# Edge gathers that read their indices in place, split over two steps

## The edit

Each edge gather reads its index column straight from the lists `src_i` and `gdst_i`, and the copies into `eidx` and the semaphore on them are gone. In the middle step of an iteration GpSimd issues gathers 0 to 2 of the next iteration, and in the following step gather 3. The edge rows' variance and power (`etr`, `er`) are now kept in tiles that have a row of four for each iteration, in place of two copies a step; ScalarE reads its scale from there by an address computed from the iteration, and VectorE reads the rows at the end.

```diff
-        est, emv, etr, er, erm = sb([P, 4, 6]), sb([P, 4, 2]), sb([P, 4]), sb([P, 4]), sb([P, 4])
+        est, emv, erm = sb([P, 4, 6]), sb([P, 4, 2]), sb([P, 4])
+        etr, er = sb([P, M_ITERS, 4]), sb([P, M_ITERS, 4])
...
+        er_f = er[:].rearrange("p i t -> p (i t)")
...
-                V.tensor_tensor(msig[:], er_d[:], etr_d[:], ALU.mult)
-                V.tensor_tensor(varb[:], etr_d[:], epsl[:], ALU.mult).then_inc(elist_s, 1)
+                V.tensor_tensor(by_unit(msig), er[:, :, 2:4], etr[:, :, 2:4], ALU.mult)
+                V.tensor_tensor(by_unit(varb), etr[:, :, 2:4], by_unit(epsl), ALU.mult).then_inc(elist_s, 1)
...
                     A.activation(eg[:, j, :], eg[:, j, :], ACT.Identity, bias=erm[:, j:j + 1],
-                                 scale=er[:, j:j + 1]).then_inc(eh_s, 1)
+                                 scale=er_f[:, bass.ds(4 * i + j, 1)]).then_inc(eh_s, 1)
...
-            def gather_edges(i):
+            def gather_edges(i, t0, t1):
                 at_least(pool, et_pe, 4 * i)
-                G.tensor_copy(eidx[i % 2][:, 0:2], src_i[:, 2 * i:2 * i + 2])
-                G.tensor_copy(eidx[i % 2][:, 2:4], gdst_i[:, 2 * i:2 * i + 2]).then_inc(eidx_s, 1)
-                pool.wait_ge(eidx_s, i + 1)
                 pool.nop(nofuse=True)
-                for t in range(4):
+                for t in range(t0, t1):
+                    side, c = (src_i, gdst_i)[t // 2], 2 * i + t % 2
                     G.indirect_dma_start(eg[:, t, :], None, x[:, :],
-                                         bass.IndirectOffsetOnAxis(ap=eidx[i % 2][:, t:t + 1], axis=0)).then_inc(egl, 16)
+                                         bass.IndirectOffsetOnAxis(ap=side[:, c:c + 1], axis=0)).then_inc(egl, 16)
...
-                G.tensor_copy(etr_d[:, 2 * i:2 * i + 2], etr[:, 2:4])
-                G.tensor_copy(er_d[:, 2 * i:2 * i + 2], er[:, 2:4])
-                G.tensor_tensor(erm[:], emn[:], er[:], ALU.mult).then_inc(er_s, 1)
+                G.tensor_tensor(erm[:], emn[:], er[:, i, :], ALU.mult).then_inc(er_s, 1)
...
-                step(t + 1, gaps={"R": (lambda: gather_edges(i + 1)) if i + 1 < M_ITERS else nothing,
+                step(t + 1, gaps={"R": following(gather_edges, 0, 3),
                                   "r3": now(edge_prod, 0)})
-                step(t + 2, gaps={"r1": now(edge_prod, 1), "R": before(fill_rows)})
+                step(t + 2, gaps={"r1": now(edge_prod, 1), "R": seq(following(gather_edges, 3, 4), before(fill_rows))})
```

More of the change, by code:

```diff
@@ L119, in gnn_ffn_kernel @@
         eg = sb([P, 4, D])
-        est, emv, etr, er, erm = sb([P, 4, 6]), sb([P, 4, 2]), sb([P, 4]), sb([P, 4]), sb([P, 4])
+        est, emv, erm = sb([P, 4, 6]), sb([P, 4, 2]), sb([P, 4])
+        etr, er = sb([P, M_ITERS, 4]), sb([P, M_ITERS, 4])
         emn = sb([P, 4])
-        er_d, etr_d, msig, varw, varb, epsl, eps2 = (sb([P, ETILES]) for _ in range(7))
+        er_f = er[:].rearrange("p i t -> p (i t)")
+        msig, varw, varb, epsl, eps2 = (sb([P, ETILES]) for _ in range(5))
         hT = sb([P, 2, KC, ROWS])
@@ L133, in gnn_ffn_kernel @@
         aC = [hT[:, 1], wq_sb[:, :, 0:ROWS]]
-        eidx = two([P, 4], I32)
         TP, FB, SMQ, SMZ, EB = [ps(), ps()], [ps(), ps()], ps(), ps(), [ps(), ps()]
@@ L158, in gnn_ffn_kernel @@
         y_s, aC_s, o_pe = sem("y_s"), [sem("aC0_s"), sem("aC1_s")], sem("o_pe")
-        eidx_s = sem("eidx_s")
         block = es.enter_context(nc.Block())
@@ L291, in node_lists, with by_unit @@
                 V.tensor_tensor(sct_i[:, 0:NCOL], node_i[:], iota_n[:], ALU.add).then_inc(lists_s, 1)
+            def by_unit(t):
+                return t[:].rearrange("p (i t) -> p i t", t=2)
             def edge_rows():
@@ L865, in edge_scale @@
                 G.tensor_scalar(emn[:], emv[:, :, 0], -1.0, 0.0, ALU.mult, ALU.add)
-                G.tensor_scalar(etr[:], emv[:, :, 1], 1.0, EPS, ALU.mult, ALU.add).then_inc(etr_s, 1)
+                G.tensor_scalar(etr[:, i, :], emv[:, :, 1], 1.0, EPS, ALU.mult, ALU.add).then_inc(etr_s, 1)
                 pool.wait_ge(etr_s, 2 * i + 1)
-                G.tensor_tensor(er[:], etr[:], neghalf[:, 0:4], ALU.pow).then_inc(etr_s, 1)
+                G.tensor_tensor(er[:, i, :], etr[:, i, :], neghalf[:, 0:4], ALU.pow).then_inc(etr_s, 1)
                 pool.wait_ge(etr_s, 2 * i + 2)
-                G.tensor_copy(etr_d[:, 2 * i:2 * i + 2], etr[:, 2:4])
-                G.tensor_copy(er_d[:, 2 * i:2 * i + 2], er[:, 2:4])
-                G.tensor_tensor(erm[:], emn[:], er[:], ALU.mult).then_inc(er_s, 1)
+                G.tensor_tensor(erm[:], emn[:], er[:, i, :], ALU.mult).then_inc(er_s, 1)
             def edge_prod(i, m):
@@ L899, in m_body @@
                 before = lambda f, *a: (lambda: f(i - 1, *a)) if i > 0 else nothing
+                following = lambda f, *a: (lambda: f(i + 1, *a)) if i + 1 < M_ITERS else nothing
                 seq = lambda *fs: lambda: [f() for f in fs]
@@ L903, in m_body @@
                               "R": seq(now(edge_scale), (lambda: mark_ranks(6, ETILES)) if i == 0 else nothing)})
-                step(t + 1, gaps={"R": (lambda: gather_edges(i + 1)) if i + 1 < M_ITERS else nothing,
+                step(t + 1, gaps={"R": following(gather_edges, 0, 3),
                                   "r3": now(edge_prod, 0)})
-                step(t + 2, gaps={"r1": now(edge_prod, 1), "R": before(fill_rows)})
+                step(t + 2, gaps={"r1": now(edge_prod, 1), "R": seq(following(gather_edges, 3, 4), before(fill_rows))})
             pool.wait_ge(lists_s, 1)
-            gather_edges(0)
+            gather_edges(0, 0, 4)
             mark_ranks(0, 6)
```

## The computation

```python
h = layernorm(x)                               # no gain, no bias
q, k, v = h @ Wq, h @ Wk, h @ Wv               # 8 heads of 64
e = (k[src] * q[dst]).sum(-1) / sqrt(64)       # per edge and head
attn = softmax of e over the edges of one dst
a = segment_sum(attn * v[src], dst)
x1 = layernorm(h + a @ Wo) * ln1_g + ln1_b
g  = layernorm(x1 + relu(x1 @ W1 + b1) @ W2 + b2) * ln2_g + ln2_b
x  = x + g
out = x + bitlinear(int8(relu(bitlinear(layernorm(x), w_up))), w_down)
```

## Where the time went without the edit

| what | before |
|---|---|
| median of 3 runs | 764.0 us (763.35 to 766.27) |
| the profiled execution's own time | 764.46 us |
| its span | 762.7 us |
| mean granted TensorE clock | 0.908 |
| TensorE matmul busy | 607.8 us (80%) |
| VectorE busy | 608.8 us (80%) |
| GpSimd busy | 543.4 us (71%) |
| ScalarE busy | 433.6 us (57%) |
| edge gathers (L858), 40 | 42.5 us busy on GpSimd, mean 1061 ns |
| index copies (L853, L854), one pair | 0.20 and 0.20 us |
| ScalarE's quantisation (L622) waiting for GpSimd's scales (L809) | 77.8 us, 25 times |
| chain of work that ended last | TensorE 36%, VectorE 22%, issue 18%, GpSimd 13% |

### Its profile

One profiled execution on the slowest core, in us unless ns is written; L12 is line 12 of the kernel. 1 busy time (PEld: TensorE's weight loads), 2 busy tenths in 40 slices (PEclk: granted clock), 3 DMA queues, 4 the chain that ended last, 5 costly groups with the idle time before them and its releaser, 6 DMA issues.

```text
span 762.7 us, 11825 instructions
## 1 busy us (share of the span) xinstructions
PE 607.8 (80%) x3218; PEld 438.5 (57%) x3218; DVE 608.8 (80%) x1615; ACT 433.6 (57%) x803; POOL 543.4 (71%) x704
## 2 busy tenths in 40 slices
PE   0094999898987987987987987998758999999631
PEld 0073777676765765865775765776535555555420
DVE  3404589999798798798798798799988999999861
ACT  0020658576485585584584574676745767676630
POOL 3775577887678778778778778778767777777631
PEclk9996999999799798898997997999968999999655
DMA  6503211213113123123123122113223343323111
GB/s 125 169 2 88 83 55 48 93 55 111 56 55 111 55 68 99 58 90 99 55 80 110 56 72 92 55 55 111 92 87 122 98 139 101 137 102 111 41 43 49
DMA packets 35676, 63.47 MB, mean 83 GB/s; under 512 B 15321, under 2 KB 20441, under 8 KB 35584
## 3 DMA queue, kind: packets, MB, share of 16 engines
q0 software_dynamic: 17280, 51.97, 21.6%
q1 hardware_dynamic: 18344, 10.95, 5.0%
HBM read 37.09 MB, written 21.06 MB: 76 GB/s over the span
## 4 chain that ended last, share of the span: by engine, by line
PE 36%; DVE 22%; issue 18%; POOL 13%; ACT 6%; DMA 3%; SPq 1%; DVEq 1%; POOLq 0%; ACTq 0%
PE bank L1075 13%; PE bank L1115 5%; POOL sb L858 4%; PE bank L998 3%; PE bank L980 3%; PE bank L1093 3%; PE bank L1018 3%; DVE sb L423 3%; POOL out_dram L832 2%; DVE sb L360 2%; DVE sb L370 2%; PE bank L1106 2%; ACT sb L629 2%; ACT sb L622 2%; POOL sb L798 2%
## 5 line engine op out<-in xcount | busy, mean ns | idle before, releaser
L1075 PE MATMUL bank<-sb 128*128 128x256 f32 x640 | 157.5, 403 | 0.7 <-ACT sb L689 0.7
L1075 PEld LDWEIGHTS bank<-sb 128*128 128x128 f32 x640 | 127.0, 203 | 20.9 <-ACT sb L689 0.9
L823 POOL DMA_INDIRECT sb<-in_x_dram,sb x80 | 88.5, 1107 | 28.8 <-issue 26.3
L832 POOL DMA_INDIRECT out_dram<-sb x80 | 83.1, 1039 | 33.3 <-issue 22.7
L622 ACT ACTIVATE sb<-sb 128x512 int16<-128x512 f32 x80 | 60.6, 806 | 77.8 <-POOL sb L809 77.8
L793 POOL TENSOR_TENSOR sb<-sb 128x1024 f32<-128x1024 f32 x40 | 95.3, 2383 | 8.2 <-DVE sb L360 8.2
L644 ACT ACTIVATE sb<-bank,sb 128x256 f32<-128x256 f32 x160 | 76.9, 561 | 19.4 <-PE bank L980 19.1
L998 PE MATMUL bank<-sb 128*96 128x256 f32 x320 | 83.3, 406 | 0.8 <-issue 0.8
L798 POOL TENSOR_TENSOR sb<-sb 128x6 f32<-128x6 f32 x41 | 56.4, 1376 | 32.4 <-DVE sb L391 31.3
L1093 PE MATMUL bank<-sb 128*128 128x256 f32 x320 | 76.5, 393 | 0.8 <-ACT sb L716 0.8
L423 DVE SCALAR_TENSOR_TENSOR sb<-bank,sb 128x512 f32<-128x512 f32 x80 | 55.9, 739 | 26.3 <-PE bank L1007 26.2
(11 more groups left out here) (184 smaller groups left out, 1265.4 us busy)
## 6 DMA issues: line engine op xcount, KB each, us to landing
sb<-sb SPq DMA_DIRECT2D x10, 512.0 KB, 3.2
sb<-in_x_dram,sb POOLq DMA_INDIRECT x120, 3.7
out_dram<-sb POOLq DMA_INDIRECT x80, 3.0
sb<-in_L_gnn_Wk_dram SPq DMA_DIRECT2D x1, 1024.0 KB, 7.1
sb<-in_L_gnn_Wq_dram SPq DMA_DIRECT2D x1, 1024.0 KB, 9.4
sb<-in_L_gnn_Wv_dram SPq DMA_DIRECT2D x1, 1024.0 KB, 8.0
sb<-in_L_gnn_Wo_dram SPq DMA_DIRECT2D x1, 1024.0 KB, 5.2
sb<-in_dst_dram SPq DMA_DIRECT2D x1, 390.6 KB
```

The source lines that it names most:

```text
L823: G.indirect_dma_start(xin[par][:, j, :], None, x[:, :], bass.IndirectOffsetOnAxis(ap=rows_i[:, 2 * u + j:2 * u + j + 1], axis=0)).then_in ...
L832: G.indirect_dma_start(out[:, :], bass.IndirectOffsetOnAxis(ap=sct_i[:, 2 * u + j:2 * u + j + 1], axis=0), res[par][:, j, :], None, bounds ...
L1075: last = T.matmul(EB[m % 2][:, side * ROWS:(side + 1) * ROWS], w[:, k, m * P:(m + 1) * P], hT[:, side, k, :], start=(k == 0), stop=(k == K ...
```

## Forecast, written ahead of the run

A GpSimd queue was taken to bound the kernel where the change acts; six iterations at 4 us (2.1 us plus about half of 3.9 us) give 24 us, two earlier ones about 2: 764 - 26 = 738 us, range 724 to 752.

## Timing with the edit

Run time went down by 2.6%.

The kernel after took 743.9 us (median of 4 runs, 742.52 to 745.18) against 764.4 us before (763.35 to 766.27): a ratio of 0.974, with a 95% interval of 0.9709 to 0.9771, so 20.5 us less. The profiled executions spanned 743.3 and 762.7 us.

The account below looks back on a forecast made before the run.

Parts of the forecast that it names:

- The main cause: Middle step of an edge iteration: GpSimd's queue of index copies and four gathers delays the powers that quantisation and L955 need.
- the first term: Ahead of the middle step's powers: 0.84 us of copies and wait plus about 1.25 us of one gather, about 2.1 us sooner.
- The step on the clock: After L955's stall: if about 0.7 us of idle leaves TensorE's clock up, up to 3.9 us more an iteration, about half counted.
- The given-back step: Following step: the moved fourth gather stands ahead of its powers, 1.25 us, turning part of the 3.9 us into a quantisation wait.
- the two earlier iterations: Two edge iterations before the six that show the stall and low clock: about 2 us gained in all.
- The power copies off the path: The dropped copies of the edge rows' powers were said to be off the path.

## Review

### Why the prediction was right, and where it was not

The prediction said that the middle step of an edge iteration waits for GpSimd. Index copies and four gathers stand there ahead of the powers which the quantisation on ScalarE, and behind it a transpose on TensorE (L955), need. Shortening that queue would make the kernel 26 us faster, 738 us (724 to 752 us). It measured 743.9 us against 764.4, 20.5 us faster.

**The main cause is right, and shown.** What made the kernel faster is the shorter queue of GpSimd ahead of the powers. It went from 6.42 to 3.84 us, and TensorE's wait before L955 from 2.78 to 0.24 us. When 2.7 us of unrelated power operations were put back into the changed kernel at that place, the wait came back (2.85 us) and the time went to 763.2 us, where it had been before the change.

**The size of the first term was off.** It counted 2.1 us an iteration: 0.84 us of copies and their wait, 1.25 us of a gather. 2.58 us left the queue, because one gather that had taken 1.44 us takes 0.96 us once no copies stand ahead of it. Counted from one L955 to the next, the intervals into the middle step lost 16.6 us over the six iterations, where 12.6 us were counted. What made that gather slow was not tested. It began 0.1 us after VectorE had begun an operation on 8x512 elements (0.68 us).

**The step on the clock was half right.** The prediction hoped that with a wait of about 0.7 us the clock would stay up, worth up to 3.9 us an iteration, and counted half. The wait became 0.24 us or less, and the clock still fell to 0.50 in five of the six middle steps; only once did it stay, and that interval gained 3.99 us. In the other five the low stretch shrank from about 10.2 to 6.8 us. Together this gave 8.6 us over six iterations, 1.4 us each, where 1.9 us were counted. In one of the five the clock fell 3.7 us after L955 began, behind a wait of 0.24 us there and of 1.26 us for ScalarE's copy of the transposed rows. The second of these the change left as long as it was.

**The given-back step named the wrong loss.** It said that the moved gather would make the following step wait for its own quantisation. With one gather moved no such wait exists: L955 starts there without one. It does appear, 1.2 to 1.7 us long in five of the six iterations, when two gathers are moved. What was lost instead is mostly time at the low clock elsewhere. Twice it fell behind a wait for VectorE at the end of the interval into an iteration's first step (2.23 and 2.42 us, 1.9 us before), and these intervals took 1.9 and 2.7 us more than before, 1.7 us of each in matmuls at 1.2 GHz. And once it fell in the last edge iteration, which gathers nothing: 2.9 us more. These 7.5 us were not in the sum, and they are more than the 5.9 us by which the forecast of 738 us was too low.

**That the sum came so near is in part luck.** The intervals into the middle step gave 4.0 us more than counted and the two earlier iterations 0.8 us more (2.8 against 2). The clock in the middle steps gave about 3 us less, and 8.2 us were lost in places that the sum did not have: 2.9 us in the last edge iteration and 5.3 us in the six intervals into a first step.

**The power copies off the path are worth nothing,** as said: with only that part of the change the kernel took 763.7 us, a ratio of 0.9997 (0.998 to 1.0014).

**What the prediction took for granted, that the parts add up, is wrong.** With the direct indices alone the kernel took 745.9 us, with the later fourth gather alone 749.6 us: 18.6 and 14.9 us less, of which the whole keeps 20.5. Either part alone takes about 1.3 us from the queue in each of six iterations and also shortens the stretch at the low clock in most of them (together 8.7 us off the intervals behind the middle step's L955 in both cases, and 8.6 us with the whole). Against the direct indices alone the whole change adds only 5.7 us in the intervals into the middle step. It loses 2.9 us of that in the last iteration, where the clock fell with the whole change and not with the direct indices alone, 1.7 us in the intervals into the first steps, and 0.9 us ahead of the six iterations.

The Trainium skill, page "TensorE: Matmul & The Clock Gate", section "HAM oscillation — how this bites in real kernels", tells of waits between groups of matmuls that bring the clock down each time anew. The traces agree: each stretch at 0.50 that was looked at lies behind such a wait, the one above behind 0.24 and 1.26 us. What decides between two stretches that look alike stays open. The last edge iteration has the same wait of 1.37 us at the same place before and after, and the clock fell only after.

### What to carry to other kernels

Look for work that stands in an in-order queue ahead of a short operation for which the bound engine waits, and take it out or move it: here 1.3 us an iteration were worth 16 us over six, about half of it because TensorE's clock then stayed low for less time. Do not add up such parts from single trials: the clock's share came whole with either part and only once with both. The place to which GpSimd's work is moved matters as much as what it leaves: one gather behind the powers in the same step cost 13 us against the same gather one step later.

### What the runs showed of the hardware

With one gather put behind the powers of the same step, a VectorE operation on 128x2 elements took 3.14 us instead of 0.17 us, and one on 32x256 elements 3.66 us instead of 0.83, while GpSimd ran a product and a large addition on end behind that gather. Neither instruction shows a wait in the profile; only its length tells.

The gain from a shorter TensorE wait is not proportional. With about 1.4 us of 2.7 us left, the stretch at 0.50 was as short (6.8 us in four of six iterations) as with almost none left (6.8 us in five of six). But once, with 1.43 us left, it was as long as before (10.2 us). With a wait gone from one place, the clock fell at another: with two gathers moved it stayed up in the middle step of the iteration shown, and just before it had fallen behind the wait for VectorE.
